# Two-layer cross attention: one set of scores in 32x32 array tiles in place of two passes of scores

### What is the reference?

```python
# layer 0: 64 queries, 64 keys, 32 heads of 16 over 8 key/value heads, LoRA of rank 16 on every weight
q, k, v = lora(x, Wq, Aq, Bq), lora(ctx, Wk, Ak, Bk), lora(ctx, Wv, Av, Bv)
attn = softmax(einsum('bhqd,bhtd->bhqt', q, repeat(k, 4)) / sqrt(16))
x = x + lora(attn @ repeat(v, 4), Wo, Ao, Bo)
# layer 1: the 512 columns are time, in 8 chunks of 64; the 64 rows are channels, 8 heads of 8
qh, kh, vh = proj(ctx, W_in, b_in)            # per chunk: 64 x 8 heads x 8
scores = einsum('bnqhd,bnkhd->bnhqk', qh, kh) / sqrt(8) + where(mask > 0, 0, -1e9)
out = (softmax(scores) @ vh) @ W_out.T + b_out
out = out.T * mask + x                        # x of layer 0
return (out - mean(out)) * rsqrt(var(out) + 1e-5)
```

### What does the change do?

Scores are made once, with keys on the partitions, as plain fp32 products that use 32 rows and 32 columns of the array each. A quad of chunks fills four PSUM banks; VectorE takes maxima over 32 keys with a transposing reduction straight from the banks, splits them into bfloat16 parts on a diagonal, TensorE turns them, and small products add them to the same banks before the exponential. The exponential of banks 0 and 1 releases these to the next quad while banks 2 and 3 are still in use. All projections are plain fp32 (no high and low parts), the output of both layers gathers in one bank, and normalisation goes through VectorE transposes. The core of the diff:

```diff
+QUADS = [("second", 0, 0), ("second", 0, 1), ("second", 1, 0), ("first", 0, 0), ("first", 1, 0), ("second", 1, 1)]
+LAST = len(QUADS) - 1
...
+        SC = ps("sc", 4)
+        V = ps("pv", 2)
+        T = ps("turned")
+        X = ps("extra")
...
-            def maxima1(j, c):
-                unit = SN1_UNITS[j] + c
-                if c == 0:
-                    pe.wait_ge(ld_km, 16 * PAIRS)
-                    pe.wait_ge(ld_fold, 16)
-                if c % 4 == 0:
-                    pe.wait_ge(ac_qm1, j * 8 + c + 4)
-                    pe.wait_ge(dv_km1, c + 4 if j == 0 else 10 + c // 2)
-                    if j and c:
-                        pe.wait_ge(po_km1, 1)
-                    if j and c == 0:
-                        pe.wait_ge(ac_km1, 2)
-                free_sn(unit)
-                for hp in range(2):
-                    mm(SN[unit % 2][:, hp * 256:(hp + 1) * 256],
-                       qm1h[:, c, 2 * hp:2 * hp + 2, :].rearrange("p h q -> p (h q)"),
-                       kb1h[:, c].rearrange("p a t -> p (a t)"), start=(hp == 0), stop=False)
-                for hp in range(2):
-                    last = mm(SN[unit % 2][:, hp * 256:(hp + 1) * 256], negc_sb[j],
-                              fold1_sb[:, 0, c].rearrange("p n h t -> p (n h t)"), start=False, stop=(hp == 1))
-                last.then_inc(pe_sn, 1)
...
-            def scores1(j, c):
-                unit = ST1_UNITS[j] + c
-                if c == 0:
-                    pe.wait_ge(ac_mt, 4 * j + 2)
-                        pe.wait_ge(ac_v1, 4)
-                if c % 4 == 0:
-                    pe.wait_ge(po_m1, j * 8 + c + 4)
-                free_st(unit)
-                bank = ST[unit % 2]
-                for n in range(2):
-                    o = bank[:, n * 256:(n + 1) * 256]
-                    kh = kb1h[:, c, 2 * n:2 * n + 2, :].rearrange("p h t -> p (h t)")
-                    kx = kx1[:, c, 2 * n:2 * n + 2, :].rearrange("p h t -> p (h t)")
-                    mm(o, kh, qm1h[:, c].rearrange("p h q -> p (h q)"), start=(n == 0), stop=False)
-                    mm(o, kx, qx1[:, c, n].rearrange("p h q -> p (h q)"), start=False, stop=False)
-                for n in range(2):
-                    for hp in range(2):
-                        last = mm(bank[:, n * 256 + hp * P:n * 256 + (hp + 1) * P],
-                                  fold1_sb[:, hp, c, n].rearrange("p h t -> p (h t)"),
-                                  mT1[:, j, c // 4, :], start=False, stop=(n == 1 and hp == 1))
-                last.then_inc(pe_st, 1)
...
+            def scores(q):
+                layer, j, cq = QUADS[q]
+                if layer == "second":
                     if j == 0:
+                        pe.wait_ge(ac_k1, 1)
+                        pe.wait_ge(dv_qm, cq + 1)
+                    else:
+                        pe.wait_ge(ac_k1, 2)
+                        pe.wait_ge(ld_qm, 16 * 16)
+                    pe.wait_ge(dv_flags, j + 1)
+                    pe.wait_ge(ld_few, 16)
+                else:
+                    pe.wait_ge(ac_k0, 2)
+                    pe.wait_ge(ac_q0, 2)
+                for half in range(2):
+                    if q:
+                        pe.wait_ge(ac_ex, 2 * q - 1 + half)
+                    for khi in range(2):
+                        for r in (2 * half, 2 * half + 1):
+                            rows = slice(r * QD, (r + 1) * QD)
+                            for c in range(4):
+                                if layer == "second":
+                                    keys = ((cq * 2 + khi) * 4 + c) * QD
+                                    weights = k1[rows, j, keys:keys + QD]
+                                    moving = qm1[rows, j].rearrange("p h (a x c q) -> p h a x c q", a=2, x=2, c=4)[
+                                        :, :, cq, :, c]
+                                else:
+                                    b, g = 2 * j + c // 2, c % 2
+                                    keys = b * S + khi * QD
+                                    weights = k0m[rows, g, keys:keys + QD]
+                                    moving = q0[rows, b].rearrange("p r q -> p (r q)")
+                                last = mm(SC[c * QD:(c + 1) * QD, r * H + khi * HALF:r * H + (khi + 1) * HALF],
+                                          weights, moving, start=(khi == 0), stop=(layer == "first" and khi == 1),
+                                          skip_group_check=True)
+                    if layer == "second":
+                        for khi in range(2):
+                            for r in (2 * half, 2 * half + 1):
+                                rows = slice(r * QD, r * QD + PARTS)
+                                for c in range(4):
+                                    keys = (cq * 4 + c) * CH + khi * QD
+                                    last = mm(SC[c * QD:(c + 1) * QD, r * H + khi * HALF:r * H + (khi + 1) * HALF],
+                                              flags[rows, j, keys:keys + QD],
+                                              neg_sb[rows].unsqueeze(1).to_broadcast([PARTS, 4, CH]), start=False,
+                                              stop=(khi == 1), skip_group_check=True)
+                    last.then_inc(pe_st, 1)
+            def turn(q):
+                pe.wait_ge(dv_p2, 2 * (q + 1))
+                pe.wait_ge(ld_few, 16)
+                for v in range(2):
+                    last = nc.tensor.transpose(T[:].bitcast(BF16)[:, v * P:(v + 1) * P],
+                                               dg[:, v].rearrange("p g k -> p (g k)"), ident_sb)
+                last.then_inc(pe_turn, 1)
+            def fold(q):
+                pe.wait_ge(dv_mT, q + 1)
+                for half in range(2):
                     for h in range(4):
+                        for r in (2 * half, 2 * half + 1):
+                            rows = slice(r * QD, r * QD + ROWS)
+                            for c in range(4):
+                                to = bank(r)[c * QD:(c + 1) * QD].rearrange("p (k h q) -> p k h q", k=2, h=4)[:, :, h]
+                                ms = mT[rows, :, c * QD:(c + 1) * QD].unsqueeze(1).to_broadcast([ROWS, 2, 2, QD])
+                                last = mm(to, selF_sb[rows, h, :], ms, start=False, stop=(h == 3),
+                                          skip_group_check=True)
+                    last.then_inc(pe_fold, 1)
+            def values(q):
+                layer, j, cq = QUADS[q]
+                if layer == "second":
+                    pe.wait_ge(ac_v1, 2 * j + 2)
+                else:
+                    pe.wait_ge(ld_v0, 16 * 8 * PAIRS)
+                for r in range(GROUPS):
+                    if r % 2 == 0:
+                        pe.wait_ge(ac_ex, 2 * q + r // 2 + 1)
+                    p = pT[:, q % 2, r * H:(r + 1) * H]
+                    if layer == "second":
+                        n, hh = r // 2, r % 2
+                        for khi in range(2):
+                            for chi in range(2):
+                                rows = slice(chi * 64, chi * 64 + 64)
+                                for h in range(4):
+                                    blk = ((cq * 2 + khi) * 2 + n) * 8 + hh * 4 + h
+                                    to = V[h * QD:(h + 1) * QD, chi * H:chi * H + HALF].rearrange(
+                                        "p (n k o q) -> p n o k q", n=2, k=2, o=2)[:, n, hh]
+                                    cols = slice(khi * HALF + h * CH, khi * HALF + (h + 1) * CH)
+                                    last = mm(to, v1b[rows, j, blk, :], p[rows, cols], start=(khi == 0),
+                                              stop=(khi == 1))
+                    else:
+                        for khi in range(2):
+                            for b in range(2):
+                                rows = slice(b * 64, b * 64 + 64)
+                                last = mm(V[r * QD:(r + 1) * QD, b * H:b * H + HALF],
+                                          v0b[rows, j, khi, r].rearrange("p g d -> p (g d)"),
+                                          p[rows, khi * HALF:(khi + 1) * HALF], start=(khi == 0), stop=(khi == 1))
+                if layer == "first":
+                    pe.wait_ge(ld_consts, 16)
+                    for khi in range(2):
+                        for r in range(GROUPS):
+                            p = pT[:, q % 2, r * H + khi * HALF:r * H + (khi + 1) * HALF]
+                            last = mm(V[r * QD:(r + 1) * QD, HALF:H], ones_sb, p, start=(khi == 0), stop=(khi == 1))
                 last.then_inc(pe_pv, 1)
...
+            project_k1(0)
+            project_q1(0)
+            project_v1(0, T)
+            scores(0)
+            pe.wait_ge(ld_cn[1], 16)
+            project_k1(1)
+            project_q1(1)
+            pe.wait_ge(dv_qm, 2)
+            project_v1(1, X)
+            pe.wait_ge(ac_v1, 2)
+            turn(0)
             pe.wait_ge(ld_a, 16)
```

(224 more changed lines are left out.)

1279 lines of the change are left out of this document (295 added, 984 removed).

### What does the profiler show before the change?

How to read it: one execution, slowest core, us unless ns; L and a number is a source line. 1 busy time by engine, 2 the same in 40 slices (tenths; PEclk the granted TensorE clock), 3 DMA queues, 4 the chain that set the end, 5 groups by cost and what they waited for, 6 DMA issues and landing times.

```text
span 90.1 us, 2133 instructions; the slowest of 8 cores (86.5 to 90.1 us)
## 1 busy us (share of the span) xinstructions
PE 75.2 (83%) x808; PEld 58.3 (65%) x808; DVE 56.8 (63%) x108; ACT 51.3 (57%) x115; POOL 58.6 (65%) x73
## 2 busy tenths in 40 slices
PE   5999289389919999999991799999999999999700
PEld 5955079256908993887770587648568887879600
DVE  0054608179791704997996237829999887796660
ACT  6007657971895807887882565648945565323420
POOL 7807200360389999999928999769999050758720
PEclk9999999999995699999999858999999999999996
DMA  1989999399998994885866600479000000000033
GB/s 25 209 208 245 291 331 333 106 199 290 238 319 210 283 233 105 213 200 120 208 146 143 165 4 0 85 224 213 16 0 0 7 0 7 0 0 0 0 116 116
DMA packets 7225, 12.64 MB, mean 140 GB/s; under 512 B 1046, under 2 KB 3734, under 8 KB 7082
## 3 DMA queue, kind: packets, MB, share of 16 engines
q1 hardware_dynamic: 7072, 12.38, 53.1%
q10 hardware_dynamic: 144, 0.13, 0.4%
HBM read 7.74 MB, written 0.80 MB: 95 GB/s over the span
## 4 chain that ended last, share of the span: by engine, by line
PE 31%; DMA 24%; SPq 14%; DVE 14%; ACT 5%; issue 5%; POOL 2%; POOLq 1%; DVEq 0%; ACTq 0%
SPq L402 9%; DMA wq_sb<-in_wq 8%; DMA fold_sb<-in_fold 8%; DMA qs<-qs 5%; PE sn L541 4%; PE sn L545 3%; PE st L593 3%; DMA xT_sb<-in_mask 3%; DVE o0h L1224 3%; PE pv L617 3%; PE pr L650 3%; SPq L386 3%; PE st L635 2%; DVE wo_sb L1262 2%; PE pr L652 2%
## 5 line engine op out<-in xcount | busy, mean ns | idle before, releaser
L886 ACT ACTIVATE wq_sb<-st 128x512 f32<-128x512 f32 x20 | 12.0, 598 | 10.9 <-PE st L597 6.0
L1203 DVE TENSOR_REDUCE m<-sn 128x8 f32<-128x512 f32 x16 | 10.6, 688 | 9.6 <-PE sn L545 9.5
L1018 POOL TENSOR_TENSOR qx<-qs,consts_sb 128x1024 fp32r<-128x1024 f32 x8 | 15.2, 1916 | 0.2 <-DMA qs<-q1l 0.2
L1018 POOL TENSOR_TENSOR kx<-ks,consts_sb 128x512 fp32r<-128x512 f32 (+1 forms) x12 | 12.3, 1046 | 0.0
L541 PE MATMUL sn<-kb1h,qm1h 128*128 128x256 f32 x32 | 8.6, 357 | 1.8 <-DMA fold_sb<-masked_rows 1.4
L593 PE MATMUL st<-qm1h,kb1h 128*128 128x256 f32 x32 | 9.8, 329 | 0.1
L594 PE MATMUL st<-qx,kx 128*128 128x256 f32 x32 | 8.2, 280 | 0.0
L541 PEld LDWEIGHTS sn<-kb1h,qm1h 128*128 128x128 f32 x32 | 5.8, 225 | 3.3 <-DMA fold_sb<-masked_rows 1.6
L593 PEld LDWEIGHTS st<-qm1h,kb1h 128*128 128x128 f32 x32 | 6.0, 188 | 2.8 <-issue 0.8
L545 PE MATMUL sn<-fold_sb,folds_sb 128*128 128x256 bf16 x32 | 7.5, 322 | 0.0
L1025 POOL TENSOR_TENSOR qx<-xT_sb,qx 128x1024 fp32r<-128x1024 f32 x1 | 2.4, 2364 | 7.6 <-ACT qx L844 7.6
(11 more groups left out here) (208 smaller groups left out, 203.9 us busy)
## 6 DMA issues: line engine op xcount, KB each, us to landing
wq_sb<-in_wq SPq DMA_DIRECT2D x2, 512.0 KB, 7.7
wo_sb<-in_wo SPq DMA_DIRECT2D x1, 1024.0 KB, 8.5
qs<-q0h SPq DMA_DIRECT2D x8, 128.0 KB, 2.4
cn_sb<-in_cn SPq DMA_DIRECT2D x2, 256.0 KB, 4.0
cT_sb<-in_cT SPq DMA_DIRECT2D x1, 512.0 KB, 7.1
wkv_sb<-in_wkv SPq DMA_DIRECT2D x1, 512.0 KB, 8.2
fold_sb<-in_fold SPq DMA_DIRECT2D x1, 512.0 KB, 6.8
xT_sb<-in_xT SPq DMA_DIRECT2D x1, 512.0 KB, 7.4
```

Source lines behind the costliest of these rows:

```text
L886: f(pT[unit % RING], ST[unit % 2][:], ACT.Exp, scale=scale).then_inc(ac_ex, 1)
L1018: g.tensor_tensor(dst, src.unsqueeze(2).to_broadcast(shape), sel.unsqueeze(1).unsqueeze(3).to_broadcast(shape), ALU.mult).then_inc(done, 1)
L1203: v.tensor_reduce(m1[:, c // 4, (c % 4) * 8:(c % 4) * 8 + 8], SN[unit % 2][:].rearrange("p (m t) -> p m t", t=CH), AX_X, ALU.max).then_inc ...
```

### What were the times without the change?

| | before |
|---|---|
| median of 3 runs | 90.94 us |
| profiled execution, its span | 90.1 us |
| TensorE matmul busy | 75.2 us (83%), 808 instructions |
| VectorE busy | 56.8 us (63%) |
| ScalarE busy | 51.3 us (57%) |
| GpSimd busy | 58.6 us (65%) |
| DMA | 12.64 MB |
| shares of the chain that ended last | PE 31%, DMA 24%, SPq 14%, DVE 14%, ACT 5% |

### Did it help?

Change in run time: +13.7%.

The kernel after takes 102.78 us (median of 6 runs, 102.08 to 107.47) against 91.44 us of the kernel before on the same chip: a ratio of 1.137, 95% interval 1.121 to 1.153. It is slower by about 11 us. The ratios of this document compare only executions within 1.5% of the fastest in which no die of the chip lagged the other, so they differ a little from the ratios of the medians.

A forecast was written before the change was run, and what follows sets the result against it. TensorE set the time before the change; the forecast followed its products: 4.5 + 30 (projections) + 37 (quads) + 2.5 (half-speed opening) + 6 (tail) = 80 us without gaps, plus 9 us of gaps, giving 89 us, range 81 to 100.

The forecast's parts named there:

- The price of TensorE's work: TensorE products after the change: all projections together 30 us, the score-to-value products of the six chunk quads 37 us.
- the products of the six quads: Score, mask, fold and value products: 6.7 us in each of four quads, 4.9 in each of two first-layer quads, 37 us.
- the projections: All projections in plain fp32, 30 us together; an untiled product of 256 columns priced at 0.43 us.
- The scores and mask products of a quad: In each chunk quad, 32 score products, eight tiles at a time, cost 1.7 us and 32 mask products 0.7 us.
- the folds: In each chunk quad, 64 folds on TensorE cost 1.4 us.
- the value products: In each chunk quad, 64 value products cost 2.8 us, at 0.36 us for 16 short instructions.
- The rival that tiles in different rows might not overlap: Strongest other side: scores cost 1.7 us more in each of six quads, time 99 us; no separate chance given.
- The term of 9 us for gaps: TensorE idle in the loop from maxima to exponentials; worst in opening quad, around first-layer quads, before last normalisation: 9 us.
- half speed for the opening only (2.5 us): Projections began at 4.58 us at about half speed, adding 2.5 us.

### Why was the prediction wrong?

The forecast was 89 us with a range of 81 to 100; measured were 102.8 us.

The main cause of the slowdown is that the new kernel leaves TensorE idle for 15 to 18 us a core where it was 8 to 9.5 us before, and that the granted clock falls to its lower level in and behind these stretches. The mean clock of a core is 0.79 to 0.93 instead of 0.95 to 0.98. Filling six of the idle stretches and a wait at the end with 93 useless products, which leaves every wait in place, brought the mean clock of the eight cores from 0.88 to 0.965 and the time from 102.8 to 96.7 us; with 70 such products placed behind their waits instead of ahead of them the kernel took 115.5 us at clocks of 0.87 to 0.91. So at least 6 of the 11 us are the clock and not work.

Point by point:

- The price of TensorE's work was right in sum, and high by about 4 us. On a core at its full clock the products of the six quads took 28 us from start to start, where the forecast had 37, and the projections 33 us, where it had 30 (an untiled product of 256 columns took 0.46 us, priced at 0.43). The scores and mask products of a quad took the 2.4 us forecast; the folds took 0.75 instead of 1.4 us, and the value products 1.5 instead of 2.8 us where no stop fell into them. With the ends of the rows ahead of each wait that is 63 us of busy time instead of 67.
- The rival that tiles in different rows might not overlap did not come about: it would have made the scores of a quad 3.4 us, and the trace has 2.0 us.
- The term of 9 us for gaps was mis-sized. The forecast saw where they lie (the opening quad, the first-layer quads, before the last normalisation), but the waits of TensorE add up to a median of 16.4 us a core, 15.4 us without the 1.0 us before its first product. VectorE's way through the first-layer output alone, transposes, reciprocal, products and transpose again, holds TensorE for 5.4 us, and 2.7 us pass ahead of the fourth turning.
- The step that failed by omission is the clock. The sum charged half speed for the opening only (2.5 us) and took every later product at the full clock, although it forecast idle stretches. On the core that kept the full clock in the kernel with 93 useless products TensorE was busy 77.3 us; without about 10 us of those products that is 67 us (63 us and the 4 us of warm-up products ahead of the first projection). On the median core of the kernel after it was busy 74.4 us. So the low clock costs some 7 us there, 5 more than was charged.
- Not forecast either: TensorE stops for 0.9 to 3.5 us a core inside rows of products that wait for nothing in the program, never in the kernel before. They are part of the 16.4 us.

By these terms 89 - 4 + 6.4 + 5 gives 96 us, and the span of the median core was 96.9 us. The rest up to 102.8 us is that the slowest core sets the time, 1.9 to 4.1 us above the median core in five of the six executions, and that the device time is 1.9 us longer than the span of the slowest core. The sum had a term for neither, since it followed the span of a single core.

Against the kernel before, the median core spans 96.9 instead of 87.4 us. Waits take 16.4 instead of 8.9 us, and TensorE is busy 74.4 instead of 73.3 us, in which two things cancel: it would be about 67 us at the full clock, 6 us less, and the low clock adds 7 us. So the work did shrink, by less than half of what the longer waits (7.5 us) and the low clock (7 us) cost. That 67 us is an estimate from the kernel with the useless products, and part of the 6 us is the low clock of the kernel before in a few stretches.

The Trainium skill (TensorE: Matmul & The Clock Gate, Part 1) states that the low clock is the default state, and that activity releases it, at 1.2 and 2.4 GHz. These runs agree on the levels (granted clocks of 0.5 and 1.0) and on activity as what holds the upper one. That the low one is the default no run here shows.

What makes TensorE stop inside rows of products is in the main known. The kernel has 1732 matmul instructions against 808, and the DMA queue that carries instructions moved 13 packets and 0.21 MB instead of 6 and 0.10 MB. All 123 such stops, in this kernel and in five variants of it, end 1.2 to 1.7 us after one of these packets has come in, so TensorE very likely waits for its instructions. Why a packet comes too late stays open: with the 1 MB load of the output weights moved earlier the stops remained at 1.2 to 4.2 us a core, and no run changed the supply itself.

### What carries over to other kernels?

When a change turns a kernel whose TensorE is fed all the time into a loop of maxima, turning and exponentials with waits of 1 to 3 us, charge part of the products behind such waits at the half clock too, not only those of the opening (here the mean clock of a core was 0.79 to 0.93); here that and the waits were worth more than all the work saved. Look at the granted clock of all cores first: the same program with spans from 91.7 to 105.6 us, nearly in the order of their clocks, is the sign. Products that nobody reads, placed ahead of a wait and no longer than it, test this in one run, and the same products behind the wait are the control.

### What did the runs show of the hardware that was not expected?

- Short idle stretches were enough: on the slowest core the clock fell after a wait of 1.57 us and again after one of 1.34 us, while the same wait of 1.34 us left it at full on six other cores. Which of them count differs from core to core and run to run, which is what spreads the cores.
- Filling wholly useless work into waits made the kernel 6% faster (102.8 to 96.7 us). The same kind of products behind the waits left the clock as low as it was (0.87 to 0.91).
- 64 instructions of 32x32 fp32 products of 256 columns, 32 products on eight tiles at a time, took 2.0 us at the full clock, where one untiled product takes 0.46 us; 64 bfloat16 products of 128 columns took 0.75 us, 12 ns each.
- TensorE stopped for up to 2.6 us between two products of one row, on every core, once it had 1732 matmul instructions in place of 808, and for up to 4.4 us in the variants. Each stop ended 1.2 to 1.7 us after a packet of instructions came in.
- The transposing maximum of 128x1024 fp32 from PSUM took 1.23 us, and reads two banks in one instruction.
